# Exponentials of the cumulated step sizes made once and broadcast from DRAM; the other exponentials in two banks in turn; another order of the loop

**Trace summary.** The page is one execution under the profiler, slowest core; times in us unless marked ns, Lnnn a source line. Parts: engine busy times, 40 slices in busy tenths (PEclk is TensorE's granted clock), DMA queues, the critical chain, the costliest instruction groups (busy, mean ns, idle before and its releaser), DMA issues. The chain is left out here.

```text
span 640.9 us, 10785 instructions
## 1 busy us (share of the span) xinstructions
PE 527.3 (82%) x3360; PEld 360.7 (56%) x3390; DVE 444.0 (69%) x1295; ACT 383.7 (60%) x611; POOL 351.5 (55%) x811
## 2 busy tenths in 40 slices
PE   0897379898898898998988888676749999999991
PEld 0576125565565565665555565455644667766671
DVE  5664427887887787797797797753655877777651
ACT  0866546768768767776775876731216555556551
POOL 5852014647747647557567566466643355555444
PEclk9967669999999999999999999986858999999996
DMA  9400000000000000000000000000044365665631
GB/s 251 101 1 7 16 2 3 0 19 17 5 19 19 14 6 19 19 3 18 19 2 18 19 3 19 16 1 17 17 111 110 88 168 150 168 160 144 157 81 34
DMA packets 35956, 32.70 MB, mean 51 GB/s; under 512 B 7115, under 2 KB 25340, under 8 KB 35899
## 3 DMA queue, kind: packets, MB, share of 16 engines
q1 hardware_dynamic: 34651, 31.53, 19.4%
q10 hardware_dynamic: 1248, 0.48, 0.3%
HBM read 23.05 MB, written 4.65 MB: 43 GB/s over the span
## 5 line engine op out<-in xcount | busy, mean ns | idle before, releaser
L942 DVE SCALAR_TENSOR_TENSOR xbc<-proj,cw,xbc 128x1021 f32<-128x1021 f32 (+2 forms) x90 | 115.1, 1279 | 10.3 <-ACT xbc L541 8.6
L732 POOL TENSOR_TENSOR Xw<-Xdt,dec_all 128x256 f32<-128x256 f32 x56 | 34.4, 615 | 129.9 <-DVE Xdt L923 129.9
L1206 PE MATMUL proj<-xT_all,w_in 128*128 128x512 f32 x180 | 92.1, 636 | 8.7 <-DVE xbc L942 8.0
L530 ACT ACTIVATE LE<-exp_bank 128x1024 f32<-128x1024 f32 x64 | 65.6, 1025 | 28.9 <-PE exp_bank L1159 28.6
L725 POOL TENSOR_TENSOR LE<-LE,xbc 128x512 f32<-128x512 f32 x56 | 71.4, 1274 | 0.0
L1257 PE MATMUL proj<-xT_all,w 128*128 128x512 f32 x128 | 68.4, 635 | 0.3
L610 ACT ACTIVATE exp_bank<-proj,b 128x512 f32<-128x512 f32 x64 | 42.4, 665 | 37.3 <-DVE xbc L1063 21.7
L1063 DVE TENSOR_TENSOR xbc<-exp_bank,LE 128x512 f32<-128x512 f32 x64 | 42.8, 689 | 30.5 <-ACT exp_bank L610 29.8
L541 ACT ACTIVATE xbc<-proj,cb,cw 128x1024 f32<-128x1024 f32 x30 | 36.1, 1205 | 43.7 <-PE proj L1206 43.7
L1188 PE MATMUL ys_bank<-LE,Xdt 128*64 128x128 f32 x512 | 53.1, 292 | 1.6 <-POOL LE L725 1.3
L1206 PEld LDWEIGHTS proj<-xT_all,w_in 128*128 128x128 f32 x180 | 32.3, 199 | 35.3 <-issue 23.6
(11 more groups left out here) (170 smaller groups left out, 1280.7 us busy)
## 6 DMA issues: line engine op xcount, KB each, us to landing
LE<-gates SPq DMA_DIRECT2D x32, 512.0 KB, 6.5
x_all<-in_u SPq DMA_DIRECT2D x16, 256.0 KB, 5.5
x_all<-on SPq DMA_DIRECT2D x16, 256.0 KB, 2.3
out_dram<-LE SPq DMA_DIRECT2D x16, 256.0 KB, 2.4
csl<-cs_rows SPq DMA_DIRECT2D x48, 4.0 KB
w<-in_W SPq DMA_DIRECT2D x2, 256.0 KB
w_in<-in_in_proj_w ACTq DMA_DIRECT2D x1, 386.0 KB, 4.3
csr<-cs_rows SPq DMA_DIRECT2D x16, 12.0 KB
```

Of the source, the lines that this page charges most:

```text
L530: nc.scalar.activation(LE[:, k % TPS, :, :], exp_bank[:, :, :], ACT.Exp).then_inc(S["exp_done"], 1)
L942: nc.vector.scalar_tensor_tensor(y, seq_cols[pair_of(s, JOBS.index(c))][:, 0:SEQ - late], cw[:, c, i:i + 1], y, ALU.mult, ALU.add).then_in ...
L1206: last = mm(seq_pair[pair_of(s, k)][:, m, :], w_in[:, col:col + P], xT_all[:, at:at + MW], start=True, stop=True)
```

**Old kernel.**

| | before |
|---|---|
| time, median of 3 | 642.72 us (642.47 to 644.37) |
| profiled execution, its own time | 642.77 us |
| its span | 640.9 us |
| granted TensorE clock, mean | 0.925 |
| PE busy | 527.3 us (82%) |
| DVE busy | 444.0 us (69%) |
| ACT busy | 383.7 us (60%) |
| POOL busy | 351.5 us (55%) |
| HBM | 43 GB/s over the span |

**Reference program.**

```python
# u: (8, 1024, 128); 4 heads of 64; state 128; xBC: 4 blocks of 128 channels
zxbcdt = layernorm(u) @ in_proj_w
xBC = silu(causal_conv1d(xBC, conv_w, conv_b))        # 4 taps
dt = softplus(dt + dt_bias); A = -exp(A_log)
# per chunk, with A_cum = cumsum(dt * A) within the chunk:
L = exp(segsum(dt * A))              # exp(A_cum[l] - A_cum[s]) for s <= l, else 0
Y_diag = einsum('bhcls,bcshp->bclhp', (C B^T) * L, X)
states = carried from chunk to chunk, scaled by exp(A_cum[-1])
Y_off = einsum('bcln,bchpn,bhcl->bclhp', C, states, exp(A_cum))
y = Y_diag + Y_off + D * x
out = rmsnorm(y * silu(z)) @ out_proj_w               # then layernorm, residual, experts
```

**Modification.** Step `exp` makes only the masked differences, in bank k % 2 of `exp_bank`; TensorE waits for the exponential before the last instead of the last. The exponentials of the cumulated sums are taken once for all tokens in the preamble (one activation on 128x256), stored to a DRAM buffer `e_rows`, and read back by broadcast DMAs straight into the first half of `LE`, one per half of a sequence (tiles 1 to 3 and 4 to 7), the next sequence's halves being read after steps `state` 3 and `state` 7. GpSimd waits for these DMAs in place of ScalarE. The constant `first3` goes. `STEPS` has another order: among others `exp` 4 to 11, `outproj`, `silu` and `back` stand at other places.

```diff
--- before.py
+++ after.py
@@ -80,7 +80,6 @@
         identb = sb("identb", [P, P], bf16)
         ones = sb("ones", [P, P])
         maskb = sb("maskb", [P, P], bf16)
-        first3 = sb("first3", [P, P], bf16)
         csl = sb("csl", [P, TPS, P], bf16)
         csr = sb("csr", [P, TPS, H * P], bf16)
         bias4 = sb("bias4", [P, H])
@@ -122,6 +121,7 @@
         s1 = [le_flat[:, k * TN:(k + 1) * TN] for k in range(12)]
         csp = le_flat[:, 12 * TN:14 * TN].bitcast(bf16)[:, 0:3 * TN].rearrange("p (k n) -> p k n", k=3)
         tri = le_flat[:, 14 * TN:14 * TN + P]
+        e_first = le_flat[:, 15 * TN:16 * TN]
         mask_f = le_flat[:, 16 * TN:16 * TN + P]
         rows_f = le_flat[:, 18 * TN:18 * TN + H * P + P]
 
@@ -169,10 +169,11 @@
         hbuf = [exp_bank[:, k, :] for k in range(2)]
         gt_bank = bt_bank[0:PT * NE, 0:P]
 
+        e_rows = nc.dram_tensor("e_rows", (1, NT * H * P), f32, kind="Internal").ap()
         cs_rows = nc.dram_tensor("cs_rows", (3, NT * H * P), bf16, kind="Internal").ap()
         gd = nc.dram_tensor("gates", (NP, PT * NE, P), f32, kind="Internal").ap()
 
-        names = """started first_consts consts consts_cast zeroed fixed_in rows_out
+        names = """started first_consts consts consts_cast zeroed fixed_in rows_out e_out
             p0_chain p0_newton p0_tr p0_evac p0_dt pre_exp pre_dve pre_pe
             proj_done z_done a0_done taps xbc_ready de_done exp_done b_done bt_done btok_done
             xdt_done m_done ch_done xw_done sd_done c_done s_ready y_done
@@ -180,6 +181,7 @@
             tr_done xft_done lg_done lg_read route route_exp compared kept weighed gtt_done gt_done gd_out f1_done
             gelu_done hg_done fout_done fout_chain fout_newton onf_done ob_done""".split()
         S = {n: sem(n) for n in names}
+        e_in = [sem(f"e_in{k}") for k in range(2)]
         cs_in = [sem(f"cs_in{k}") for k in range(2)]
         u_in = [sem(f"u_in{g}") for g in range(NM)]
         x1_saved = [sem(f"x1_saved{k}") for k in range(2)]
@@ -203,18 +205,18 @@
 
         STEPS = [
             ('job', 0),
-            ('chunk', 0), ('exp', 4), ('conv', 0), ('conv', 1),
-            ('chunk', 1), ('conv', 2), ('state', 0), ('square', 1), ('outproj', 1), ('sum', 1), ('exp', 5),
-            ('chunk', 2), ('job', 1), ('ms', 1), ('exp', 6), ('chain', 1), ('silu', 0), ('conv', 3), ('state', 1),
-            ('exp', 7), ('newton', 1), ('conv', 4), ('conv', 5),
-            ('chunk', 3), ('state', 2), ('apply', 1), ('job', 4), ('back', 0), ('state', 3), ('gate', 0),
-            ('chunk', 4), ('x1', 1), ('job', 2), ('exp', 8), ('conv', 6), ('conv', 7), ('outproj', 0),
-            ('chunk', 5), ('square', 0), ('sum', 0), ('conv', 8), ('exp', 9), ('state', 4), ('ms', 0), ('chain', 0),
-            ('job', 3),
-            ('chunk', 6), ('conv', 9), ('newton', 0), ('exp', 10), ('conv', 10), ('silu', 1), ('conv', 11),
-            ('silu', 2), ('logits', 0), ('state', 5), ('silu', 3), ('apply', 0),
-            ('chunk', 7), ('job', 5), ('state', 6), ('back', 1), ('exp', 11), ('x1', 0), ('state', 7), ('logits', 1),
-            ('gate', 1),
+            ('chunk', 0), ('conv', 0),
+            ('chunk', 1), ('state', 0), ('square', 1), ('sum', 1), ('conv', 1), ('exp', 4), ('conv', 2),
+            ('chunk', 2), ('outproj', 1), ('exp', 5), ('ms', 1), ('job', 1), ('chain', 1), ('conv', 3), ('state', 1),
+            ('exp', 6), ('newton', 1), ('exp', 7), ('conv', 4), ('conv', 5), ('apply', 1), ('exp', 8),
+            ('chunk', 3), ('silu', 0), ('state', 2), ('job', 4), ('state', 3), ('gate', 0), ('job', 2),
+            ('chunk', 4), ('back', 0), ('x1', 1), ('conv', 6),
+            ('chunk', 5), ('square', 0), ('sum', 0), ('exp', 9), ('conv', 7), ('state', 4), ('outproj', 0),
+            ('conv', 8), ('silu', 1), ('ms', 0), ('job', 3), ('chain', 0),
+            ('chunk', 6), ('exp', 10), ('conv', 9), ('conv', 10), ('newton', 0), ('exp', 11), ('logits', 0),
+            ('conv', 11), ('apply', 0), ('state', 5),
+            ('chunk', 7), ('job', 5), ('state', 6), ('back', 1), ('silu', 3), ('x1', 0), ('silu', 2), ('state', 7),
+            ('logits', 1), ('gate', 1),
         ]
 
 
@@ -395,7 +397,11 @@
             for k in range(3):
                 sp.dma_start(cs_rows[k, :].rearrange("(a r l) -> r a l", a=2, l=P),
                              csp[:, k, :].rearrange("p (a l) -> p a l", a=2)).then_inc(S["rows_out"], 16)
+            sp.wait_ge(S["pre_exp"], 6)
+            sp.dma_start(e_rows[0, :].rearrange("(a r l) -> r a l", a=2, l=P),
+                         e_first.rearrange("p (a l) -> p a l", a=2)).then_inc(S["e_out"], 16)
             sp.wait_ge(S["rows_out"], 48)
+            sp.wait_ge(S["e_out"], 16)
 
             def load_rows(s, half):
 
@@ -408,8 +414,22 @@
                     src = cs_rows[k, at:at + HT * H * P].rearrange("(t h l) -> h t l", t=HT, h=H)
                     sp.dma_start(csl[3 + H * k:3 + H * k + H, to, :], src).then_inc(cs_in[half], 16)
 
+            def load_e(s, half):
+
+                HT = TPS // 2
+                lo = 1 - half
+                at = (s * TPS + half * HT + lo) * (H * P)
+                src = e_rows[:, at:at + (HT - lo) * H * P].rearrange("o (t n) -> o t n", n=H * P)
+                sp.dma_start(LE[:, half * HT + lo:(half + 1) * HT, 0, :], src.to_broadcast([P, HT - lo, H * P])
+                             ).then_inc(e_in[half], 16)
+
             load_rows(0, 0)
             load_rows(0, 1)
+            sp.wait_ge(S["p0_tr"], NM)
+            sp.wait_ge(S["consts_cast"], 5)
+            sp.wait_ge(S["fixed_in"], 16 * (TPS + 1))
+            load_e(0, 0)
+            load_e(0, 1)
 
             def emit(s, par, scan, proj, prev):
                 for what, k in steps(scan, proj, prev):
@@ -422,6 +442,11 @@
                         sp.wait_ge(S["de_done"], s * TPS + (half + 1) * TPS // 2)
                         sp.wait_ge(cs_in[half], (s + 1) * 64)
                         load_rows(s + 1, half)
+                    elif what == "state" and proj and k % (TPS // 2) == TPS // 2 - 1:
+                        half = k // (TPS // 2)
+                        sp.wait_ge(S["c_done"], s * TPS + k + 1)
+                        sp.wait_ge(e_in[half], (s + 1) * 16)
+                        load_e(s + 1, half)
 
             run_bodies(sp, emit)
 
@@ -505,6 +530,9 @@
                                          ).then_inc(S["pre_exp"], 1)
                     nc.scalar.activation(tot_all[:, :, :].rearrange("p t h -> p (t h)"), tot_cols, ACT.Exp
                                          ).then_inc(S["pre_exp"], 1)
+                if k == 4:
+                    act.wait_ge(S["pre_dve"], 14)
+                    nc.scalar.activation(e_first, tail_bank[:, 0:TN], ACT.Exp).then_inc(S["pre_exp"], 1)
 
             def emit(s, par, scan, proj, prev):
                 for what, k in steps(scan, proj, prev):
@@ -527,7 +555,7 @@
                     elif what == "exp":
                         act.wait_ge(S["de_done"], T + 1)
                         wait(act, "c_done", (s - 1) * TPS + k + 1)
-                        nc.scalar.activation(LE[:, k % TPS, :, :], exp_bank[:, :, :], ACT.Exp).then_inc(S["exp_done"], 1)
+                        nc.scalar.activation(LE[:, k % TPS, 1, :], exp_bank[:, k % 2, :], ACT.Exp).then_inc(S["exp_done"], 1)
                     elif what == "chunk":
                         act.wait_ge(S["bt_done"], T + 1)
                         wait(act, "c_done", T - 1)
@@ -652,15 +680,13 @@
             nc.gpsimd.memset(hs[:, :, :], 0.0).then_inc(S["zeroed"], 1)
             nc.gpsimd.memset(csl[:, :, :], 0.0).then_inc(S["zeroed"], 1)
             nc.gpsimd.memset(csr[:, :, :], 0.0).then_inc(S["zeroed"], 1)
-            nc.gpsimd.memset(first3[:, :], 0.0).then_inc(S["zeroed"], 1)
-            pool.wait_ge(S["zeroed"], 7)
+            pool.wait_ge(S["zeroed"], 6)
 
             def casts():
 
                 pool.wait_ge(S["first_consts"], 96)
                 pool.wait_ge(S["consts"], 16 * len(loads))
                 nc.gpsimd.tensor_copy(fixed[0:3 + 3 * H, :], rows_f[0:3 + 3 * H, :]).then_inc(S["consts_cast"], 1)
-                nc.gpsimd.tensor_copy(first3[0:3, :], rows_f[0:3, H * P:H * P + P]).then_inc(S["consts_cast"], 1)
                 nc.gpsimd.tensor_copy(identb[:, :], ident[:, :]).then_inc(S["consts_cast"], 1)
                 nc.gpsimd.tensor_copy(maskb[:, :], mask_f).then_inc(S["consts_cast"], 1)
                 for c in range(2):
@@ -719,7 +745,9 @@
                             decay_state(s, k - 1)
                         if k >= 1:
 
-                            pool.wait_ge(S["exp_done"], T + 1)
+                            half = k // (TPS // 2)
+                            if k == 1 or k == TPS // 2:
+                                pool.wait_ge(e_in[half], (s + 1) * 16)
                             pool.wait_ge(S["xbc_ready"], (s + 1) * NCONV)
```

(9 more changed lines are left out.)

**After the run.** Change in run time: -0.55%.

The changed kernel takes 639.40 us, median of 5 runs (638.24 to 640.99), against 642.72 us before; the ratio is 0.9945, with a 95% interval of 0.9921 to 0.9969. It is faster by 0.55%, about a fifth of the 16 us that were forecast. The profiled execution after is the longest of the five, with the lowest granted clock of them (0.923; the others had 0.928 to 0.934), so the two profiles lie closer together than the medians.

A forecast was written before the change was run, and what follows sets the result against it. TensorE was taken to bound the loop. Seven sequences with projections give 15 us, the start 4, the preamble costs 3, the last sequence gives 1: 17 us, of which 16 kept, so 627 us, range 616 to 637.

The forecast's parts named there:

- TensorE bounds the loop: Loop over eight sequences: TensorE, busy 62.20 of 70 us, sets the time, a tenth lost to waits on VectorE and ScalarE.
- Its rival: Loop: held by handshakes more than TensorE's columns; new order opens waits of about 1 us per sequence; 648 us; slower 0.09.
- 2.1 us per sequence from the exponent step: Loop: one matmul less, half the exponential and two banks save at most 2.7 us per sequence, taken as 2.1.
- Waits for the last exponential, 1.0 us per sequence: Loop: with two banks TensorE no longer waits for the last exponential; 7.9 us in all, 1.0 us per sequence.
- The strongest way to the other side: Loop: new order opens VectorE and GpSimd waits, about 1 us per sequence beyond savings; with longer preamble 648 us; slower 0.09.
- The start: 4 us gained, 3 us lost: Start: four chained exponentials shortened save some 4 us; the preamble's extra exponential, table switches, store and read cost about 3.
- The broadcasts cost nothing: Loop DMA: 1.75 MB per sequence, each half landing in 10 to 13 us, well ahead of its reader, should cost nothing.

**Why the prediction was wrong.**

**The outcome.** The kernel became 0.55% faster (ratio 0.9945) where 16 us, or 2.5%, were forecast. The main cause is that the loop's period is set by a chain of waits through VectorE's work up to the variance, GpSimd's Newton steps and its product Xw, and TensorE's state matmuls. In the changed kernel neither the matmuls of the exponents nor the exponentials lie on it, and in the kernel before only one exponential of eight and the matmuls of one exponent step did. Leaving one Newton iteration of 1.13 us out of the changed kernel cut the period from 46.00 to 44.94 us and the kernel to 629.3 us; putting a third exponent matmul back left it at 639.3 us. Both were done on the changed kernel; for the kernel before, the chain is read from its trace alone.

**"TensorE bounds the loop" (the step that failed).** The prediction read this from TensorE's busy time, 62.20 of 70 us before the change. With the third matmul put back, TensorE was busy 83.01 us of two sequences instead of 80.57, and the two sequences took 91.90 us instead of 91.99. The extra work filled gaps in which TensorE had waited for VectorE, ScalarE and GpSimd. The prediction named waits on VectorE and ScalarE only; in two sequences before, 2.1 of 10.2 us of TensorE's waits were for GpSimd. Its rival, that the loop is held by its handshakes more than by TensorE's columns, had the mechanism right, but it was priced at 648 us. The Trainium skill, "Perfetto Trace Analysis", section "Identifying the Most-Contended Engine", says that the busy share of matmuls is not a good measure of how close TensorE is to its roofline. Here it was no measure of what a saving on TensorE is worth either: with the third matmul it rose from 88% to 90% of the two sequences at the same time. The rule of the same section, to improve the engine that is most occupied first, with TensorE judged by its weight loads (40.43 of 70 us) in place of its matmuls, names VectorE (56.74 of 70 us), which has about 28 of the chain's 46 us. It does not lead to GpSimd, busy 47.50 of 70 us, the least of the four engines, where one Newton iteration less was worth 10 us. What the section "Optimization Strategy" asks for, to find the gaps of an engine and what it waits for in each, is what found the chain.

**2.1 us per sequence from the exponent step.** This term was 2.1 us and measured 0.67, the fall of the period from 46.67 to 46.00 us. Its parts were sized nearly rightly: matmuls stand 0.22 us apart, and the exponential fell from 1.02 to 0.60 us, 3.4 us of ScalarE per sequence where 4 were forecast. But they were summed as if all of them lay on the path. With the order of before and everything else of the change, the period was 46.45 us in sequences at full clock, 0.22 us less than before, and the kernel took 646.8 us (ratio 1.0062 to the kernel before); in its profiled execution four sequences in which TensorE's clock fell for a few us came out 0.7 to 1.6 us longer than before. So the light step earns a third of the 0.67 us by itself, and the gain of the whole kernel needs both.

**Waits for the last exponential, 1.0 us per sequence.** This was worked out as 7.9 us over eight sequences. Of these, 3.3 us were the three waits of 1.12 us between the four exponentials ahead of the loop, which the prediction counted a second time in its 4 us for the start; the loop had 0.65 us in each of seven sequences before, and 0.35 after. The worth of the two banks lay elsewhere: the new order puts exponent steps close together, and with TensorE again waiting for the last exponential there the kernel took 668.3 us, with 7.7 us of such waits in two sequences. With the whole old step in the new order it took 679.4 us. In both kernels the granted clock in mid-loop was below 1.00 as well (0.93 to 0.96, and 0.90 to 0.93), so the waits are not the whole of the loss. The strongest way to the other side that the prediction named, the new order opening waits, was therefore real as a danger, though for the exponentials on ScalarE and not for VectorE and GpSimd; the two banks kept it away.

**The start: 4 us gained, 3 us lost.** Both terms came out larger, and their sum nearly right. From the preamble's exponential into `dec_all` to the first Btok copy the changed kernel took 19.08 us (74.04 to 93.12) and the kernel before 20.94 (71.22 to 92.16): 1.9 us gained. The first exponential of the loop came 4.3 us later after `dec_all` (13.58 for 9.27 us), and from it to the first Btok copy went 6.2 us less (5.50 for 11.68). In the two profiled executions the gain is hidden by a difference in TensorE's clock: by 74 us the changed kernel was already 2.8 us late, on the same instructions, since its TensorE ran for a while at half the clock (below). Its first sequence was another 2.8 us slower in this execution, and the clock goes with it. The first sequences before, after, with the third matmul put back, and without the later broadcasts:

```profile
92.16:134.34 42.18, 35.97 (x243) 22.07 (x246) 33.82 (x67) 30.40 (x39) 21.68 (x36) 1.00 0.03 9
93.12:138.06 44.94, 37.40 (x238) 23.11 (x238) 33.76 (x67) 26.06 (x39) 21.62 (x36) 0.92 0.12 41
93.46:135.94 42.48, 35.83 (x246) 22.18 (x246) 33.66 (x67) 26.16 (x39) 21.60 (x36) 1.00 0.12 41
90.69:133.94 43.25, 35.70 (x238) 22.28 (x238) 33.66 (x67) 26.05 (x38) 21.58 (x36) 0.96 0.02 8
```

With the granted clock at 1.00, 0.96 and 0.92 the kernels with the new step and order took 42.48, 43.25 and 44.94 us.

**The broadcasts cost nothing.** Right: without them the kernel took 639.4 us too. Their time to land was over-estimated, 10 to 13 us per half against 4.8 us for the larger and 4.2 us for the smaller half.

**How the 1.7 us between the two spans come about.** Minus is a gain. +2.8 us to `dec_all`, -1.9 to the first chunk, +2.8 in the first sequence, -3.2 in the next five, +0.4 in the seventh, -2.6 in the last sequence and behind it. Not settled: which exchange of places in the list earns the 0.67 us per sequence. No kernel isolated a single one.

**What to carry to other kernels.**

In a loop in which all engines are busy for 65 to 90% of the time, none of them need be the limit: before pricing a saving, follow the waits backwards through one whole period, and count only what lies on that chain. A cheap question settles most of it: double the suspected work, and if the time stays, that work is not on the chain of this kernel. Mind that another order has another chain. Two buffers in turn may be worth little in the old order (waits of 0.65 us per sequence here) and be what a new order rests on, so the two should be priced together.

**What the runs showed of the hardware.**

TensorE's granted clock differed between executions on identical instructions. From 45 to 60 us, ahead of everything that the change adds, these are the rows before and after:

```profile
45.00:60.00 15.00, 14.41 (x100) 13.25 (x98) 6.40 (x5) 9.66 (x17) 5.80 (x14) 0.84 0.03 8
```

```profile
45.00:60.00 15.00, 14.41 (x85) 12.64 (x85) 6.41 (x5) 9.22 (x16) 5.33 (x12) 0.73 0.03 8
```

TensorE was busy for 14.41 us in both, at a mean clock of 0.84 and 0.73; within it, from 45 to 50 us, the clock was 0.91 before and 0.50 after, that is at 1.2 GHz throughout. It cost about 2.8 us, nearly as much as the change gained: ScalarE's instructions of the changed kernel were 0.4 us ahead at 45 us and 3.1 us late at 50 us. Up to 45 us the clock was the same in both (0.73 and 0.72 from 30 to 35 us, 0.59 and 0.60 from 35 to 40, 0.75 and 0.74 from 40 to 45). From 50 to 55 us it was 1.00 before and 0.73 after: the engine fell to the lower level between 40 and 45 us in both and came back at different times. The Trainium skill, "TensorE: Matmul & The Clock Gate", Part 1, says of a kernel's start that the number of matmuls at the low clock varies from run to run of one kernel. These two traces show a low stretch of varying length later in the kernel.

In the loop the granted clock was 1.00 from 140 to 410 us in the kernels before and after, where TensorE's longest waits per sequence were 1.0 and 1.2 us. In the new order with the whole old exponent step TensorE waited 2.6 us until 279.3 us, and from 280 to 286 us its granted clock was 0.50, that is 1.2 GHz; the same came back in each later sequence of the middle. Two sequences on the same instructions, one at full clock and one at a mean of 0.96, took 46.4 and 47.5 us.

A broadcast of 1 MB from DRAM landed 4.8 us after its issue, while one of 512 KB of the gates took 6.4: the first repeats one row of 8 KB in all partitions, by pieces of 2 KB, and has the DMA queues nearly to itself (DMA share 0.14 from 200 to 270 us). Which of the two makes it quicker was not tried. The bytes read from HBM grew from 23.05 to 37.73 MB, by 14.68 MB, which is what the seven 256 KB tiles of eight sequences come to, though `e_rows` holds only 128 KB.
